# A decoder block on eight cores: the roots' rows turned ahead of the raw query, two weight products between the second and third turn and two behind x2's, fewer fills and nine more at the end

## The chip, the cores and the metric

The kernel is written for the engines of a Trainium2 chip by hand and runs on 8 cores of it, four on each die. The time is the device time of the slowest core in microseconds. No core waits for another; each computes its share from its own inputs. One core's engines are TensorE (PE in the rows), VectorE (DVE), ScalarE (ACT), GpSimd (POOL) and SyncE (SP), each with its own instruction stream, and they are tied together by semaphores alone. PEld is TensorE's weight load.

## What is computed

A block of a decoder over x of 4 batches, 256 tokens and 128 channels, in float32. Each of the 8 cores does 128 tokens of one batch (a half), with the keys and values of all 256. Cut to what matters:

```python
def reference(x, ctx, ...):
    n = layernorm(x)
    q, k, v = split(n @ w_qkv)                       # 8 heads of 16
    scores = q @ k.T / 4 masked causal               # 256 keys
    scores += head_scales * (q[:3] . dirs) * (k[:3] . dirs)
    x = x + (softmax(scores) @ v) @ w_out
    n = layernorm(x)                                 # cross attention, one head
    p = softmax((n @ Wq + bq) @ (ctx @ Wk + bk).T)   # 1601 context rows of 64
    x = x + p @ (ctx @ Wv + bv)
    n = layernorm(x)                                 # 8 experts, 2 of them weighed in, and a shared one
    moe = sum_e share_e * (gelu(n @ up_e + up_b_e) @ down_e + down_b_e) + shared expert
    return x + moe / (max|moe| + eps)
```

## The kernel before

Each engine's program is one straight list of instructions in `decoder_half`, so the order of work on an engine is the order in which the code is written, and a wait holds everything behind it on that engine. There are 8 PSUM banks of 512 float32 columns; `bank(n, lo, hi)` is a slice of one. Products in float32 appear as two MATMUL rows each, turns (a transpose against the identity) as one.

TensorE's list, as far as the change touches it:

- 31 fills (`WARM_START`; a fill is a 128x128 bf16 product of ones whose result nobody reads, made by `busy`, line 397), then the turns of the centred x of the own and the other half (line 413), and the first mask product (`mask`, line 408; a mask opens a head's score bank).
- q_raw from the own half (line 419), which waits for ScalarE's copy of the turned x (xcT). Then `turned_column` twice (line 402): the two columns of rstd (1/standard deviation of each token, from GpSimd's power, line 337) spread as rows over a bank, which ScalarE copies to `root`. Then k (line 425) and a mask, then q = geo x q_raw (line 429), which waits for ScalarE's copy of q_raw, two masks, and the values v (line 435), two products.
- `WARM_KEYS` = 3 fills, and the scores of heads 0, 2, 4, 6 (line 441), which wait for VectorE's k (line 796, from k's bank and root) and q (line 790, two of them). Four masks, the scores of heads 1, 3, 5, 7, and `WARM_SCORES` = 4 fills; the last of them signals the scores of the last heads.
- VectorE takes maxima (lines 803, 807), ScalarE eight exponentials (line 679) in the order of the heads. Turn n (`turned(n)`, line 465, two transposes) waits for exponential n. Its banks are `turned_bank[n // 2]`, a pair of heads in each; VectorE copies the first three pairs (line 813) and ScalarE the last two heads. `sum_heads` (line 472) multiplies the turned probabilities with v once the copy of their pair is there.
- Behind turn 2: four products of weights alone, wout (line 494), w2 (line 495) and the two one-column products of b2 (lines 496 and 497), the last of which signals `weights_filled`. ScalarE copies wout, and later w2 and b2, to SBUF.
- After the attention: x1 and x2c (lines 521, 522), from which ScalarE takes the sum of squares and VectorE copies x2cT (line 832); wv, a product of weights alone (line 523), copied by ScalarE; qx (line 526), which waits for w2 and x2cT; a small product (line 528), `WARM_WAIT` = 1 fill, the turned rstd column (line 402), which waits for wv's copy and for rstd; a small product and `WARM_QUERY` = 9 fills; then the context scores (line 539), which wait for VectorE's qx (lines 836 and 838: qx_raw times the turned column, plus b2).
- Cross attention and experts follow. The last product (line 622) adds the experts' sum; VectorE scales the result and SyncE stores it.

ScalarE's order there: the copies of xcT, q_raw, root, v; the exponentials; the two probsT copies; wout, rdenT, w2, b2; the squares; wv, qx_raw, c_parts.

## Time and profile before

| | |
|---|---|
| median of 3 runs | 49.49 us (49.38 to 54.58) |
| profiled execution | 49.68 us |
| its span, slowest core (core 1) | 47.8 us |
| spans of the other cores | 47.2 to 47.6 us |
| PE busy | 43.4 us, 91% of the span |
| DVE, ACT, POOL busy | 25.4, 25.2, 7.8 us |
| granted TensorE clock | 0.990 to 1.000 of full |

The span goes from the first to the last instruction of a core; 1.9 us of the execution lie outside of it. Busy times of TensorE come from matmuls whose ends are modelled and that overlap: a row's start is exact, and its duration has a drain of some 0.17 us in it, in which the next product already runs. The granted clock reads 1.00 also where the starts of the fills are twice as far apart as later, so the level at which the array runs (1.2 or 2.4 GHz) is read from those starts.

### The profile page before, as it was taken

What the parts mean: (1) busy time and instruction counts of PE and PEld (TensorE: products, weight loads), DVE (VectorE), ACT (ScalarE), POOL (GpSimd) and SP (SyncE); (2) the same over time, 40 slices, a digit from 0 to 9 for tenths busy, and PEclk for the clock granted to TensorE, in tenths of its full rate; (3) what the DMA queues carried; (4) which work ended last, traced back from release to release, by engine and by line L of the source; (5) the groups of instructions that cost most, each with busy time, mean ns of one, the idle gap of its engine ahead of it and who ended that gap; (6) DMA issues with size and microseconds to landing.
All of it is one profiled execution on the core that took longest, in us unless ns stands there. A gap on an engine that the chain in (4) does not pass through costs nothing.

```text
span 47.8 us, 1054 instructions; the slowest of 8 cores (47.2 to 47.8 us)
## 1 busy us (share of the span) xinstructions
PE 43.4 (91%) x376; PEld 36.4 (76%) x376; DVE 25.4 (53%) x84; ACT 25.2 (53%) x89; POOL 7.8 (16%) x24
## 2 busy tenths in 40 slices
PE   3999999999999978999999999999999999999400
PEld 3996787569655967475777889999999999999200
DVE  3155525798580224398934312917899453277430
ACT  0670243599728151059748832199999947620000
POOL 1926300000000043023800031390000000000000
PEclk9999999999999999999999999999999999999997
DMA  0587899999999997998994000000000000000001
GB/s 0 112 226 61 256 292 277 332 282 319 298 339 339 363 323 235 299 265 245 350 350 178 41 0 0 7 7 0 0 0 0 0 0 0 0 14 0 0 0 55
DMA packets 2021, 7.01 MB, mean 147 GB/s; under 512 B 352, under 2 KB 1120, under 8 KB 1632
## 3 DMA queue, kind: packets, MB, share of 16 engines
q1 hardware_dynamic: 1728, 6.81, 48.0%
q10 hardware_dynamic: 288, 0.13, 1.0%
q8 instruction: 3, 0.05, 0.4%
q14 instruction: 2, 0.02, 0.1%
HBM read 6.88 MB, written 0.07 MB: 145 GB/s over the span
## 4 chain that ended last, share of the span: by engine, by line
PE 89%; DVE 4%; issue 1%; DVEq 0%
PE banks L606 18%; PE banks L617 17%; PE banks L397 9%; PE banks L465 5%; PE banks L559 5%; PE banks L566 5%; PE banks L472 4%; PE banks L539 4%; PE banks L441 3%; PE banks L408 2%; PE banks L402 2%; PE banks L478 2%; PE banks L419 2%; PE banks L413 1%; PE banks L425 1%
## 5 line engine op out<-in xcount | busy, mean ns | idle before, releaser
L617 PE MATMUL banks<-expert_in,hid 128*128 128x128 f32 x72 | 9.0, 275 | 0.0
L617 PEld LDWEIGHTS banks<-expert_in,hid 128*128 128x128 f32 x72 | 8.5, 192 | 0.0
L744 ACT ACTIVATE hid<-banks,ffn_in 128x128 f32<-128x128 f32 x28 | 7.6, 380 | 1.3 <-PE banks L606 1.3
L606 PE MATMUL banks<-x3T,expert_in 128*128 128x128 f32 x56 | 7.3, 276 | 0.0
L606 PEld LDWEIGHTS banks<-x3T,expert_in 128*128 128x128 f32 x56 | 6.7, 192 | 0.0
L397 PE MATMUL banks<-const-bfloat16-1.0 128*128 128x128 bf16 x51 | 5.4, 275 | 0.8 <-PEq L997 0.8
L397 PEld LDWEIGHTS banks<-const-bfloat16-1.0 128*128 128x128 bf16 x51 | 4.8, 130 | 1.1 <-issue 1.1
L337 POOL TENSOR_TENSOR rstd<-var_eps,minus_half 128x1 f32<-128x1 f32 (+1 forms) x3 | 1.9, 632 | 17.4 <-ACT squares L655 16.3
L917 DVE SCALAR_TENSOR_TENSOR acc<-banks,mix,acc 128x128 f32<-128x128 f32 x8 | 2.8, 351 | 3.2 <-PE banks L617 3.1
L679 ACT ACTIVATE probs<-banks,nmax 128x256 f32<-128x256 f32 x8 | 3.7, 475 | 0.6 <-DVE nmax L803 0.6
L744 ACT ACTIVATE hid<-pre,ffn_in 128x128 f32<-128x128 f32 x8 | 2.4, 388 | 1.3 <-DVE pre L879 1.3
L465 PE MATMUL banks<-ident,probs 128*128 128x128 f32 x16 | 2.8, 287 | 0.0
L913 DVE SCALAR_TENSOR_TENSOR acc<-down_b_in,mix,acc 128x128 f32<-128x128 f32 x7 | 2.5, 352 | 0.2
L559 PE MATMUL banks<-ident,cprobs 128*128 128x128 f32 x13 | 2.5, 294 | 0.0
L813 DVE COPY probsT<-banks 128x512 f32<-128x512 f32 x3 | 2.1, 688 | 0.9 <-PE banks L465 0.9
L700 ACT ACTIVATE cprobs<-banks,step_nmax 128x384 f32<-128x384 f32 x2 | 1.1, 576 | 2.5 <-DVE step_nmax L841 2.5
L566 PE MATMUL banks<-cprobsT,ctx_in 128*64 128x128 f32 x26 | 2.4, 284 | 0.0
L465 PEld LDWEIGHTS banks<-ident,probs 128*128 128x128 f32 x16 | 1.7, 146 | 0.7 <-issue 0.4
L606 PE MATMUL banks<-x3cT,expert_in 128*128 128x128 f32 x16 | 2.2, 281 | 0.0
L651 ACT ACT_TABLE_LOAD x1 | 1.3, 1283 | 1.6 <-PEq L997 1.6
L472 PE MATMUL banks<-probsT,v 128*32 128x128 f32 x32 | 2.1, 279 | 0.0
L606 PEld LDWEIGHTS banks<-x3cT,expert_in 128*128 128x128 f32 x16 | 1.9, 191 | 0.2 <-DVE x3cT L870 0.2
(171 smaller groups left out, 72.7 us busy)
## 6 DMA issues: line engine op xcount, KB each, us to landing
expert_in<-expert_w SPq DMA_DIRECT2D x3, 1536.0 KB, 15.6
down_b_in<-down_b SPq DMA_DIRECT2D x1, 576.0 KB, 17.6
cT<-ctxT SPq DMA_DIRECT2D x1, 448.0 KB, 6.4
ctx_in<-ctx SPq DMA_DIRECT2D x1, 416.0 KB, 7.7
cross_in<-cross_pack SPq DMA_DIRECT2D x1, 257.5 KB, 4.9
key_in<-key_pack SPq DMA_DIRECT2D x1, 129.0 KB, 2.7
x_in<-x_pack SPq DMA_DIRECT2D x1, 64.5 KB, 2.1
geo_in<-geo_pack ACTq DMA_DIRECT2D x1, 64.5 KB, 2.9
```

What stands on the lines that cost most here:

```text
L397: last = mm(to, ones, ones, start=True, stop=True)
L465: last = tr(to[:, t * P:(t + 1) * P], probs[:, ORDER[n], t * P:(t + 1) * P], ident[:])
L472: last = mm(heads_bank[rows, :], head_values(t, h), probsT[:, h, t * P:(t + 1) * P], start=(h % 2 == 0 and t == 0), stop=(h % 2 == 1 and t ...
L559: last = tr(bank(to, (i - a) * P, (i - a + 1) * P), cprobs[:, i * P:(i + 1) * P], ident[:])
L566: last = mm(to[half * KD:(half + 1) * KD, :], ctx_in[:, ORDER_KEYS[i], :], cprobsT[:, i, :], start=start and n < 2, stop=stop and n >= len ...
L606: last = mm(bank(e % 4, i * P, (i + 1) * P), up_in(e, i), x3T[:] if e >= RAW else x3cT[:], start=True, stop=True)
L617: last = mm(to, hid[:, e % 4, i, :], down_in(e, i), start=(i == 0), stop=(e < E and i == IT - 1))
L679: a.activation(probs[:, h, :], score(h), ACT.Exp, bias=nmax[:, n:n + 1], accum_out=den1[:, h:h + 1]).then_inc(probs_ready, 1)
L744: a.activation(hid[:, e % 4, i, :], pre[:, e, i, :] if e < RAW else bank(e % 4, i * P, (i + 1) * P), ACT.Gelu, bias=ff("up_b")[:, e * IT + ...
L813: return d.tensor_copy(probsT[:, one:other + 1:other - one, :], turned_bank[n].rearrange("p (a k) -> p a k", a=2))
L913: link(d.scalar_tensor_tensor(out=acc[:], in0=down_b_in[:, e, :], scalar=mix[:, e:e + 1], in1=so_far, op0=ALU.mult, op1=ALU.add))
L917: last = d.scalar_tensor_tensor(out=acc[:], in0=down_bank[e % 3], scalar=mix[:, e:e + 1], in1=acc[:], op0=ALU.mult, op1=ALU.add)
```

## The change

It does four things.

1. The two turned columns of rstd (the roots) are issued ahead of q_raw, in another bank (3 for 4), and ScalarE copies root ahead of q_raw. The wait for root's copy moves to the fourth mask, which writes that bank.
2. There is 1 fill for 3 ahead of the scores, and 3 for 4 behind them. Nine fills are added after the last product of TensorE's program, in bank 0.
3. wout and w2 are computed behind turn 1 and ahead of turn 2; the two products of b2 leave this place. The banks 1 and 2 change roles: pair 1 is turned in bank 2, the weight products go to bank 1.
4. The two products of b2 stand behind x2c's and ahead of wv's; their group waits for w2's copy, and ScalarE copies b2 behind wv. The turned rstd column behind qx waits for b2's copy in place of wv's.

```diff
-WARM_KEYS = 3
-WARM_SCORES = 4
+WARM_KEYS = 1
+WARM_SCORES = 3
+PAST_BLOCK = 9
...
-        root_bank, q_raw_bank, q_bank, k_bank = bank(4, T, 2 * T), bank(6, 0, P), bank(6, P, 2 * P), bank(7, 0, T)
+        root_bank, q_raw_bank, q_bank, k_bank = bank(3, T, 2 * T), bank(6, 0, P), bank(6, P, 2 * P), bank(7, 0, T)
...
-        turned_bank = [bank(0), bank(1), bank(3)]
+        turned_bank = [bank(0), bank(2), bank(3)]
...
-        heads_bank, rden_bank = bank(6, 0, P), bank(1, 0, P)
+        heads_bank, rden_bank = bank(6, 0, P), bank(2, 0, P)
...
-        wout_bank, w2_bank, b2_bank = bank(2, 0, V), bank(2, V, 2 * V), bank(2, 2 * V, 2 * V + 2)
+        wout_bank, w2_bank, b2_bank = bank(1, 0, V), bank(1, V, 2 * V), bank(1, 2 * V, 2 * V + 2)
...
-        wv_bank, x2_bank = bank(1, 2 * P, 2 * P + V), bank(5, 0, V + 1)
+        wv_bank, x2_bank = bank(1, 3 * P - 1, 4 * P), bank(5, 0, V + 1)
...
             mask(0)
+            pe.wait_ge(rstd_ready, 1)
+            turned_column(root_bank[:, 0:P], rstd[:, 0, 0:1])
+            turned_column(root_bank[:, P:T], rstd[:, 0, 1:2]).then_inc(root_turned, 1)
             pe.wait_ge(key_loaded, 16)
             pe.wait_ge(own_ready, 1)
             mm(q_raw_bank, kf("wq"), xcT[:, 0:P], start=True, stop=True).then_inc(q_raw_filled, 1)
-
-            pe.wait_ge(rstd_ready, 1)
-            turned_column(root_bank[:, 0:P], rstd[:, 0, 0:1])
-            turned_column(root_bank[:, P:T], rstd[:, 0, 1:2]).then_inc(root_turned, 1)
...
             mask(4)
+
+            pe.wait_ge(root_ready, 1)
             mask(6)
-            pe.wait_ge(root_ready, 1)
...
             turned(0)
             turned(1)
-            turned(2)
...
             mm(wout_bank, cf("woutT"), centre[:], start=True, stop=True)
-            mm(w2_bank, cf("wqT"), cf("wkT_twice_bk"), start=True, stop=True)
-            mm(b2_bank[:, 0:1], cf("wkT_twice_bk")[:, 0:P], cf("bq"), start=True, stop=True)
-            mm(b2_bank[:, 1:2], centre[:, 1:V], cf("bv"), start=True, stop=True).then_inc(weights_filled, 1)
+            mm(w2_bank, cf("wqT"), cf("wkT_twice_bk"), start=True, stop=True).then_inc(weights_filled, 1)
+            turned(2)
             turned(3)
...
             mm(x2c_bank, wout[:, 1:V], oT[:], start=False, stop=True).then_inc(x2c_filled, 1)
+
+            pe.wait_ge(w2_ready, 1)
+            mm(b2_bank[:, 0:1], cf("wkT_twice_bk")[:, 0:P], cf("bq"), start=True, stop=True)
+            mm(b2_bank[:, 1:2], centre[:, 1:V], cf("bv"), start=True, stop=True)
             mm(wv_bank, cf("wvT_twice"), centre[:], start=True, stop=True).then_inc(wv_filled, 1)
-            pe.wait_ge(w2_ready, 1)
             pe.wait_ge(x2cT_ready, 1)
...
-            pe.wait_ge(wv_ready, 1)
+            pe.wait_ge(b2_ready, 1)
             pe.wait_ge(rstd_ready, 2)
...
+            busy(bank(0, 0, P), PAST_BLOCK)
...
+            act.wait_ge(root_turned, 1)
+            copy(root[:], root_bank).then_inc(root_ready, 1)
             act.wait_ge(q_raw_filled, 1)
             copy(q_raw[:], q_raw_bank).then_inc(q_raw_ready, 1)
-            act.wait_ge(root_turned, 1)
-            copy(root[:], root_bank).then_inc(root_ready, 1)
...
-            copy(b2[:], b2_bank).then_inc(b2_ready, 1)
             act.wait_ge(x1_filled, 1)
             sum_squares(1, x1_bank)
             act.wait_ge(wv_filled, 1)
             copy(wv[:], wv_bank).then_inc(wv_ready, 1)
+            copy(b2[:], b2_bank).then_inc(b2_ready, 1)
```

**TensorE from behind the first mask to the first scores.** Before (masks and identb are a mask product, rstd the roots, xcT 128x128 q_raw, xcT 128x256 k, q_raw with geo the q product, wv_in the values, const the fills, k with q the scores):

```order
L419 MATMUL banks<-xcT,key_in 128x128 [waits own_ready,key_loaded]
L402 MATMUL banks<-ident,rstd 128x128 [waits rstd_ready]
L402 MATMUL banks<-ident,rstd 128x128
L425 MATMUL banks<-xcT,key_in 128x256 [waits other_ready]
L408 MATMUL banks<-masks,identb 128x256
L429 MATMUL banks<-q_raw,geo 128x128 [waits q_raw_ready,geo_ready]
L408 MATMUL banks<-masks,identb 128x256 x2
L435 MATMUL banks<-wv_in,xcT 128x128 [waits wv_loaded,root_ready]
L435 MATMUL banks<-wv_in,xcT 128x128
L397 MATMUL banks<-const-bfloat16-1.0 128x128 x3
L441 MATMUL banks<-k,q 128x256 [waits k_ready,q_ready]
```

Now:

```order
L403 MATMUL banks<-ident,rstd 128x128 [waits rstd_ready]
L403 MATMUL banks<-ident,rstd 128x128
L423 MATMUL banks<-xcT,key_in 128x128 [waits own_ready,key_loaded]
L425 MATMUL banks<-xcT,key_in 128x256 [waits other_ready]
L409 MATMUL banks<-masks,identb 128x256
L429 MATMUL banks<-q_raw,geo 128x128 [waits q_raw_ready,geo_ready]
L409 MATMUL banks<-masks,identb 128x256
L409 MATMUL banks<-masks,identb 128x256 [waits root_ready]
L436 MATMUL banks<-wv_in,xcT 128x128 [waits wv_loaded]
L436 MATMUL banks<-wv_in,xcT 128x128
L398 MATMUL banks<-const-bfloat16-1.0 128x128
L442 MATMUL banks<-k,q 128x256 [waits k_ready,q_ready]
```

The roots stand ahead of q_raw and k directly behind it; one fill is left ahead of the scores.

**TensorE from behind turn 1 to turn 3.** Before (two rows with probs are one turn, first turn 2 and then turn 3, whose second row is left out before; 128x129 with centre is wout, the other 128x129 w2, the 128x1 ones are b2's):

```order
L465 MATMUL banks<-ident,probs 128x128 [waits probs_ready]
L465 MATMUL banks<-ident,probs 128x128
L494 MATMUL banks<-centre,cross_in 128x129 [waits centre_ready,cross_loaded]
L495 MATMUL banks<-cross_in 128x129
L496 MATMUL banks<-cross_in 128x1
L497 MATMUL banks<-cross_in,centre 128x1
L465 MATMUL banks<-ident,probs 128x128 [waits probs_ready]
```

Now:

```order
L494 MATMUL banks<-centre,cross_in 128x129 [waits centre_ready,cross_loaded]
L495 MATMUL banks<-cross_in 128x129
L466 MATMUL banks<-ident,probs 128x128 [waits probs_ready]
L466 MATMUL banks<-ident,probs 128x128
L466 MATMUL banks<-ident,probs 128x128 [waits probs_ready]
L466 MATMUL banks<-ident,probs 128x128
```

Two weight products stand ahead of turn 2, the third turn in order, and none between turns 2 and 3, where four stood.

**TensorE from x2c's product to the turned rstd column.** Before (oT with wout is x2c, centre with cross_in 128x129 is wv, x2cT with w is qx):

```order
L522 MATMUL banks<-oT,wout 128x128
L523 MATMUL banks<-centre,cross_in 128x129
L526 MATMUL banks<-x2cT,w 128x128 [waits x2cT_ready,w2_ready]
L528 MATMUL banks<-cross_in 128x1
L397 MATMUL banks<-const-bfloat16-1.0 128x128
L402 MATMUL banks<-ident,rstd 128x128 [waits rstd_ready,wv_ready]
L534 MATMUL banks<-w,x2cT 128x1
```

Now:

```order
L521 MATMUL banks<-oT,wout 128x128
L524 MATMUL banks<-cross_in 128x1 [waits w2_ready]
L525 MATMUL banks<-cross_in,centre 128x1
L526 MATMUL banks<-centre,cross_in 128x129
L528 MATMUL banks<-x2cT,w 128x128 [waits x2cT_ready]
L530 MATMUL banks<-cross_in 128x1
L398 MATMUL banks<-const-bfloat16-1.0 128x128
L403 MATMUL banks<-ident,rstd 128x128 [waits rstd_ready,b2_ready]
L536 MATMUL banks<-w,x2cT 128x1
```

b2's two products are ahead of wv's, and the column waits for b2's copy, which ScalarE makes behind wv's where it stood behind w2's.

## Rows read from the trace of the kernel before

**Rows 1.** The cores: span, mean granted clock

```profile
core 0: 47.2 us, clock 1.000
core 1: 47.8 us, clock 0.994
```

**Rows 2.** Timeline, core 1, start: start us, us, engine, line, what, count

```profile
0.76 3.47 PE L397 MATMUL banks<-const-bfloat16-1.0 128*128 128x128 bf16 x31 [0.76 <-PEq L997]
```

**Rows 3.** Timeline, core 1, TensorE from the first mask to the first scores

```profile
4.65 0.42 PE L408 MATMUL banks<-masks,identb 128*128 128x256 bf16 x1
5.10 0.77 PE L419 MATMUL banks<-xcT,key_in 128*128 128x128 f32 x2
5.66 0.63 PE L402 MATMUL banks<-ident,rstd 128*128 128x128 f32 x2
6.09 0.70 PE L425 MATMUL banks<-xcT,key_in 128*128 128x256 f32 x2
...
6.74 0.39 PE L429 MATMUL banks<-q_raw,geo 128*128 128x128 f32 x2
...
7.62 0.34 PE L397 MATMUL banks<-const-bfloat16-1.0 128*128 128x128 bf16 x3
7.89 0.71 PE L441 MATMUL banks<-k,q 32*128 32x256 f32 x8
```

**Rows 4.** Timeline, core 0, TensorE over the same stretch

```profile
5.07 0.46 PE L419 MATMUL banks<-xcT,key_in 128*128 128x128 f32 x2
...
6.12 0.39 PE L429 MATMUL banks<-q_raw,geo 128*128 128x128 f32 x2
...
7.28 0.71 PE L441 MATMUL banks<-k,q 32*128 32x256 f32 x8
```

**Rows 5.** Timeline, core 1, the other engines over the same stretch

```profile
4.01 0.79 POOL L337 TENSOR_TENSOR rstd<-var_eps,minus_half 128x2 f32<-128x2 f32 x1 [1.09 <-DVE var_eps L774]
...
5.90 0.28 ACT L651 ACTIVATE q_raw<-banks 128x128 f32<-128x128 f32 x1 [0.95 <-PE banks L419]
...
7.27 0.60 DVE L790 SCALAR_TENSOR_TENSOR q<-banks,key_in,root 128x128 f32<-128x128 f32 x2
```

**Rows 6.** Timeline, core 1, TensorE: turns, weight products, first sum of heads

```profile
9.97 1.10 PE L465 MATMUL banks<-ident,probs 128*128 128x128 f32 x6
...
11.35 0.28 PE L496 MATMUL banks<-cross_in 128*128 128x1 f32 x2
...
11.72 0.63 PE L465 MATMUL banks<-ident,probs 128*128 128x128 f32 x4
12.28 0.63 PE L472 MATMUL banks<-probsT,v 128*32 128x128 f32 x8
```

**Rows 7.** Timeline, core 1, exponentials one and four, VectorE's first pair copy

```profile
9.08 0.47 ACT L679 ACTIVATE probs<-banks,nmax 128x256 f32<-128x256 f32 x1 [0.56 <-DVE nmax L803]
...
10.83 0.20 ACT L679 ACTIVATION_READ_ACCUMULATOR probs<-banks,nmax 128x1 f32 x1
...
11.09 0.68 DVE L813 COPY probsT<-banks 128x512 f32<-128x512 f32 x1
```

**Rows 8.** Timeline, core 1, ScalarE's w2 and b2, TensorE around qx

```profile
15.02 0.27 ACT L651 ACTIVATE w<-banks 128x129 f32<-128x129 f32 x1
15.18 0.18 ACT L651 ACTIVATE b<-banks 128x2 f32<-128x2 f32 x1
...
16.56 0.39 PE L523 MATMUL banks<-centre,cross_in 128*128 128x129 f32 x2
...
17.20 0.46 PE L526 MATMUL banks<-x2cT,w 128*128 128x128 f32 x2 [0.25 <-DVE x2cT L832]
...
17.75 0.29 PE L402 MATMUL banks<-ident,rstd 128*128 128x128 f32 x1
```

**Rows 9.** Timeline, core 1, the end: last product, the store's issue

```profile
44.34 0.39 PE L622 MATMUL banks<-acc,ident 128*128 128x128 f32 x2
...
45.85 0.35 SPq L319 DMA_DIRECT2D out<-y  x1
```

## The prediction

> **What bounds the kernel now.** I first read the spans of the cores, since the slowest core is the time. Core 1 takes 47.8 us and core 0 takes 47.2 [rows 1]. The timelines of TensorE place the whole difference: both cores start q_raw at 5.07 to 5.10, but the first score product starts at 7.28 on core 0 and at 7.89 on core 1, 0.61 later [rows 3, 4]. From there the two run alike. The reason is TensorE's clock. The 31 fills take 3.47 us, 112 ns each for 128 columns [rows 2], which is the 1.2 GHz level; three fills at 7.62 take 0.34 with one drain of 0.22 in it, 56 to 60 ns each [rows 3], the 2.4 GHz level. On core 1 the clock rises at about 6.3 us: the two passes of k are 6.09 to 6.79, one slow and one fast. On core 0 it is up before the q product.
>
> Then I followed TensorE and what it waits for, since an edit is worth something only where it is waited for. There are three such places.
>
> - To the first score product, TensorE's own queue decides: the fills start at 7.62, three take 0.17 of array time, and the scores start 0.10 behind them, at 7.89. VectorE's first q would have let it start at about 7.75: q's pair starts at 7.27 and one takes 0.34 (the pair is 0.60) [rows 3, 5].
> - From the scores on, ScalarE's eight exponentials run without a gap. The first starts at 9.08, 1.19 behind the scores, and one is finished every 0.455; the fourth's sum is there at 11.03 [rows 7]. The turn of head three could start 0.1 behind that but starts at 11.72, because the four weight products are ahead of it [rows 6]. Here TensorE is late, and stays late: the first sum of heads is at 12.28, though VectorE's copy of the first pair, which it needs, ended at 11.77 [rows 6, 7].
> - Behind x2's product TensorE waits 0.25 for x2cT and starts qx at 17.20 [rows 8]. The wait covers the wv product at 16.56.
>
> **Part 1, the roots ahead of q_raw.** rstd is ready at 4.80 (4.01 + 0.79) [rows 5]. The mask ahead of it holds the array from 4.65 for 256 slow columns, 0.21, to 4.87, and q_raw starts only at 5.10 as it needs xcT. The roots fit into this hole. The pair takes 0.43 slow (5.66 to 6.09) and q_raw 0.56 (5.10 to 5.66) [rows 3]. So on core 1: roots 4.90, q_raw 5.33, k 5.89 in place of 6.09. That is 0.20 for k, but not for q: q_raw is finished 0.23 later than now, its copy ends near 6.41 in place of 6.18 [rows 5], and q's product can start 0.14 to 0.2 behind it, at 6.55 to 6.6. TensorE itself gets there at 6.63 (k's rest and a mask), in place of 6.74. I take **0.11** on core 1. On core 0 the same reckoning gives roots 4.90, q_raw about 5.22 (the rise helps), its copy behind root's copy on ScalarE, 5.69 to 5.97, and q's product at 6.11 against 6.12 now [rows 4]: **0**. Bounds: 0.20 if q_raw's copy is no bound, and a loss of 0.1 if ScalarE's root copy, now ahead, holds q_raw back.
>
> **Part 2, two fills fewer ahead of the scores.** 2 x 0.056 = **0.11**, as TensorE decides the start. Part 1 and 2 together put the scores at 7.67 on core 1 and 7.17 on core 0. VectorE's q would allow 7.65 and 7.10, so it is now almost even: the bound below is 0, if q becomes the later one. The values of v are copied at the same time as before or 0.1 earlier; the fifth mask, which waits for them, then stands ready within 0.03 of them.
>
> **Part 3, one fill fewer behind the scores.** The first turn starts at 9.97, its exponential is through at 9.66 (11.03 less three times 0.455), so a fill could give 0.056 here, but turn one waits for the second exponential anyway [rows 6, 7]. **0**.
>
> **Part 4, the weight products.** The two that stay (0.22 each, as wv's 0.39 less a drain of 0.17 [rows 8]) go between turns one and two. Six turn products span 1.10 there, of which 6 x 0.11 and a drain are work and about 0.25 is idle [rows 6]. The other two go away from here: 11.35 to 11.72, 0.37. In core 1's times of today, shifted by nothing: turn one is through at 10.43, the products at 10.87, turn two at 11.09, turn three starts at 11.14 as its exponential allows, turn four at 11.60 (fifth exponential 11.49), through at 11.82, and the first sum of heads at about 11.93, where VectorE's copy (11.09 + 0.68, and 0.11 to be seen) also lets it start. Against 12.28 that is **0.35**. What follows is TensorE's own order up to the last turn, for which the last exponential (12.86) is early enough; VectorE's and ScalarE's copies of turned heads wait for TensorE and move along. Bounds: 0.62 if nothing waited (0.37 + 0.25 of idle), 0.12 if the copy of the first pair came 0.23 later.
>
> **Part 5, the two products behind x2's.** They take 0.37 and stand ahead of wv's, which moves from 16.56 to about 16.92 and still is through at 17.14, before x2cT lets qx start at 17.20 [rows 8]. The cover is just long enough, with 0.06 left. But wv is filled at 17.31 in place of 16.95, ScalarE copies wv from 17.34, then b2 from 17.50 (one copy starts 0.16 behind the other [rows 8]) to 17.68; qx_raw's copy, queued behind them, would start at 17.69 anyway. The turned rstd column now waits for b2: 17.68 and about 0.14 to be seen make 17.84 in place of 17.75. VectorE's product for qx waits for this column, and the nine fills behind it have slack. **Loss 0.09.** Bounds: 0, if b2 is no later than now's column, and 0.3, if the two products take twice as long and push qx, the copies and the column.
>
> The Trainium skill (TensorE: Matmul & The Clock Gate, LDWEIGHTS) has a weight load take its columns over 1.2 GHz, 107 ns for 128, however few columns the product has; by an estimate from it the four loads of the two one-column products are 0.43, and wv would be 0.06 later, the loss 0.15. The row has 0.37 for the same four, and the trace decides.
>
> **Part 6, nine fills at the end.** The last product starts at 44.34 and the output leaves at 45.85 [rows 9]. Nine fills take 0.5 and end near 45.1, while VectorE works on another bank: 0 for the span. Uncovered, it would be 0.5. The other banks change no shape and no count: 0.
>
> **Sum.** Core 1: 0.11 + 0.11 + 0.35 - 0.09 = 0.48. Core 0: 0.11 + 0.35 - 0.09 = 0.37. Core 1 stays the slowest, and 47.8 becomes 47.3. The profiled execution took 49.68 as a whole, so 49.20. The median of the three runs shown is 0.19 below it, 49.01 by the same saving. I take 49.1. Everything later is a chain of TensorE's own work that only starts earlier; the inputs are there.
>
> **Rivals.**
> - *The gain between the turns is not passed on* (VectorE's pair copies or the last exponentials become the bound). For it: copy one and copy two today start 0.40 and 0.46 after a wait, so this engine has little else to do, but the first copy is already as early as the maxima allow. Against: 0.11 between the two conditions at worst. Part 4 is then 0.12: 49.3 to 49.4.
> - *b2's path costs 0.3*: ScalarE does wv, b2 and qx_raw in a row, and the column comes at 18.05. Against: the rows have 0.06 to spare. 49.3 to 49.4.
> - *No change*: parts 1 and 2 fall to q's product on VectorE, and one of the above comes as well: 49.4 to 49.6.
> - *More than forecast*: nothing of part 5 is paid, part 4 is 0.5: 48.8.
> - *Slower than before, through the clock.* There are fewer fills where the clock has just risen, and the rows price a late rise: core 1's from q_raw to the scores takes 0.58 more than core 0's (2.79 against 2.21) for a rise some 1.2 us later. If the rise on the slowest core came 1 us later than today, the 0.48 is gone; and each microsecond of TensorE's work that falls back to 1.2 GHz costs one more, so 0.5 us of such work takes the gain, and 2 us (the stretch from q's product to the scores, 1.15, and about as much behind it) would give 49.2 + 2.0 = 51.2. Against: the 31 fills ahead of the rise stay, the roots close the hole at 4.87, and more idle time than two fills is nowhere added. The Trainium skill (TensorE: Matmul & The Clock Gate, Part 1) says that the array starts throttled, is released by sustained activity and throttled again by idleness; the slow 31 fills and the fast later ones agree.
>
> **How the numbers follow.** Forecast (48.95 to 49.3) 0.55; turns not passed on 0.12; b2's path 0.12; no change 0.08; more 0.07; slower by the clock 0.06 (of which a third beyond 2%). The range 48.7 to 49.6 holds all but the last and tails of the others. 2% of 49.49 is 0.99, about what a measurement of this kernel can tell from no change; only unforeseen extras reach 48.5: faster 0.03, within 0.94, slower 0.03.
>
> **What the new profile would show.** Roots' turned columns at about 4.9 and the scores at 7.2 where the clock is early; the first sum of heads about 2.85 behind the first exponential's start, in place of 3.2; qx's first wait shorter than 0.1; the rstd column behind b2's copy by 0.14, and 0.64 behind qx's start in place of 0.55. The forecast is wrong if the first sum of heads is no closer to the exponentials, if qx waits for TensorE's own queue, or if fills on the slowest core still are 112 ns each after the scores.

## The result and the profile after

The changed kernel is 1.1% faster: median 49.22 us (48.8 to 49.45) against 49.77 us, 20 runs each; the ratio is 0.9894 with a 95% interval of 0.9867 to 0.9922, which is 0.39 to 0.66 us. That lies within what was forecast (0.37 to 0.48 off, 49.1 us, range 48.7 to 49.6) and below the 2% at which a verdict of faster would be given. Two of the 20 runs of the kernel before, 51.58 and 54.58 us, fell into a slower state, and the ratio leaves them out.

| | before | after |
|---|---|---|
| profiled execution | 49.68 us | 49.02 us |
| span of the slowest core | 47.8 us (core 1) | 47.2 us (core 5) |
| PE busy | 43.4 us | 43.5 us |

The two profiled executions are 0.66 us apart, which is more than the stretches below account for. The slowest core before, core 1, has its clock rise 1.65 behind the first mask. The slowest one after, core 5, has it rise 0.45 behind the mask and is last because its mask starts late (4.99). The comparisons below therefore go by stretches between starts on TensorE of one core. Behind the scores these are the same on all eight cores to 0.01 us, which makes a difference of 0.05 us readable where the time itself is not known to better than about 0.15. The moment of the rise is read from the starts as well: passes of 128 float32 columns stand 0.21 apart at the low level of the clock and 0.11 at the high one, and the first that are closer than 0.21 give it to some 0.05. The spans after, one row of each die (columns as in [rows 1]):

```profile
core 1: 46.8 us, clock 1.000
core 5: 47.2 us, clock 1.000
```

TensorE from the first mask to the scores, core 5 (start, duration, engine, line, what, count), the counterpart of [rows 3, 4]. Line numbers have shifted by one to four: L409 is a mask, L403 the roots, L423 q_raw, L425 k, L429 q, L398 fills, L442 the scores.

```profile
4.99 0.42 PE L409 MATMUL banks<-masks,identb 128*128 128x256 bf16 x1
5.20 0.51 PE L403 MATMUL banks<-ident,rstd 128*128 128x128 f32 x2
5.55 0.39 PE L423 MATMUL banks<-xcT,key_in 128*128 128x128 f32 x2
5.77 0.60 PE L425 MATMUL banks<-xcT,key_in 128*128 128x256 f32 x2
...
6.45 0.46 PE L429 MATMUL banks<-q_raw,geo 128*128 128x128 f32 x2
...
7.41 0.22 PE L398 MATMUL banks<-const-bfloat16-1.0 128*128 128x128 bf16 x1
7.56 0.71 PE L442 MATMUL banks<-k,q 32*128 32x256 f32 x8
```

The mask and k on core 0 of the kernel before, which [rows 4] leave out:

```profile
4.62 0.42 PE L408 MATMUL banks<-masks,identb 128*128 128x256 bf16 x1
...
5.58 0.60 PE L425 MATMUL banks<-xcT,key_in 128*128 128x256 f32 x2
```

The roots start 0.21 behind the mask, into the hole, and k 0.78 behind it in place of 0.96 on core 0 before. But q's product starts 1.46 behind the mask, hardly earlier than the 1.50 of [rows 4], and takes 0.46 where it took 0.39. The scores are 2.57 behind the mask; core 0 before had 2.66. The clock rose on core 0 0.60 behind the mask, 0.15 later than here, so this is not yet what the roots are worth; equal cores are compared under "The roots behind q_raw again".

ScalarE on the same core (L655 is the copy helper):

```profile
5.75 0.38 ACT L655 ACTIVATE root<-banks 128x256 f32<-128x256 f32 x1 [0.45 <-PE banks L403]
6.03 0.27 ACT L655 ACTIVATE q_raw<-banks 128x128 f32<-128x128 f32 x1
```

q_raw's bank is full at 5.94 (5.55 + 0.39), and its copy starts 0.09 later, behind root's. It ends at 6.30 and q's product follows 0.15 after that: q waits for q_raw, while TensorE stands still.

The attention on core 5, the counterpart of [rows 6, 7]: TensorE, then ScalarE's first exponential and VectorE's two pair copies.

```profile
10.10 0.39 PE L494 MATMUL banks<-centre,cross_in 128*128 128x129 f32 x2
...
10.54 1.10 PE L466 MATMUL banks<-ident,probs 128*128 128x128 f32 x6
11.57 0.63 PE L473 MATMUL banks<-probsT,v 128*32 128x128 f32 x8
```

```profile
8.75 0.47 ACT L683 ACTIVATE probs<-banks,nmax 128x256 f32<-128x256 f32 x1 [0.45 <-DVE nmax L807]
```

```profile
10.76 1.27 DVE L817 COPY probsT<-banks 128x512 f32<-128x512 f32 x2
```

The first exponential is 1.19 behind the scores, as before. The first sum of heads is 2.82 behind it, in place of 3.20, and 4.01 behind the scores in place of 4.39. VectorE's first two copies now follow each other without the 0.40 of waiting between them, and the first sum starts 0.14 behind the end of the first copy (10.76 + 0.68), so it is this copy that the sum now waits for.

Behind x2c on core 5, the counterpart of [rows 8]: TensorE, and ScalarE.

```profile
15.62 0.39 PE L521 MATMUL banks<-oT,wout 128*128 128x128 f32 x2
...
16.21 0.47 PE L526 MATMUL banks<-centre,cross_in 128*128 128x129 f32 x2
16.52 0.39 PE L528 MATMUL banks<-x2cT,w 128*128 128x128 f32 x2
...
17.11 0.32 PE L403 MATMUL banks<-ident,rstd 128*128 128x128 f32 x1
...
18.30 1.74 PE L541 MATMUL banks<-cT,qx 64*128 64x384 f32 x8 [0.20 <-DVE qx L842]
```

```profile
16.72 0.28 ACT L655 ACTIVATE wv<-banks 128x129 f32<-128x129 f32 x1 [0.53 <-PE banks L526]
16.89 0.17 ACT L655 ACTIVATE b<-banks 128x2 f32<-128x2 f32 x1
16.95 0.28 ACT L655 ACTIVATE qx_raw<-banks 128x128 f32<-128x128 f32 x1
```

qx no longer waits for x2cT (its row has no wait any more); it stands behind TensorE's own products and starts 0.90 behind x2c in place of 0.87. TensorE's weight loads (PEld) show what its queue is made of there:

```profile
15.74 0.30 PEld L524 LDWEIGHTS banks<-cross_in 128*128 128x128 f32 x2
...
16.41 0.30 PEld L528 LDWEIGHTS banks<-x2cT,w 128*128 128x128 f32 x2
```

Six loads, four of b2's products and two of wv's, start from 15.74 on and qx's follow at 16.41, 0.11 each. The rstd column starts 0.59 behind qx in place of 0.55, 0.05 behind the end of b2's copy. The context scores are 2.68 behind x2c in place of 2.58.

The end on core 5, the counterpart of [rows 9]:

```profile
43.94 0.69 PE L398 MATMUL banks<-const-bfloat16-1.0 128*128 128x128 bf16 x9
...
45.23 0.35 SPq L320 DMA_DIRECT2D out<-y  x1
```

The nine fills are over 0.6 before the store is issued, and the stretch from the context scores to the store is 26.93, as before (26.94).

### The profile page after: what moved, and what is told of

Same layout as the page of the kernel before. It is cut to its first block, busy times and chain, and to the rows that moved or that the text cites. A ratio compares the mean times of both kernels' runs of the same rounds, so it can differ in the third digit from the quotient of the medians.

```text
span 47.1 us, 1064 instructions; the slowest of 8 cores (46.7 to 47.2 us)
## 1 busy us (share of the span) xinstructions
PE 43.5 (92%) x382; PEld 36.3 (77%) x382; DVE 25.3 (54%) x84; ACT 25.0 (53%) x89; POOL 7.8 (16%) x24
## 4 chain that ended last, share of the span: by engine, by line
PE 90%; DVE 3%; issue 1%; DVEq 0%
PE banks L608 18%; PE banks L619 17%; PE banks L398 9%; PE banks L466 5%; PE banks L561 5%; PE banks L568 5%; PE banks L473 4%; PE banks L541 4%; PE banks L442 3%; PE banks L403 3%; PE banks L409 2%; PE banks L479 2%; PE banks L414 1%; PE banks L598 1%; PE banks L436 1%
## 5 line engine op out<-in xcount | busy, mean ns | idle before, releaser
L398 PE MATMUL banks<-const-bfloat16-1.0 128*128 128x128 bf16 x57 | 6.0, 271 | 0.8 <-PEq L1001 0.8
L398 PEld LDWEIGHTS banks<-const-bfloat16-1.0 128*128 128x128 bf16 x57 | 5.2, 129 | 1.1 <-issue 1.1
```

Of the source, the lines that this page charges most:

```text
L398: last = mm(to, ones, ones, start=True, stop=True)
```

## The experiments

The table gives stretches in us, read from the starts on all cores of a kernel's profiled execution; a difference of two starts can be 0.01 off. "Mask to scores" depends on when a core's clock rises; it is given for the lowest and the highest of the eight cores, and since the rise falls differently in each execution, these two can't be compared from row to row. The last three are the same on all cores.

| kernel | mask to scores, lowest / highest core | q's product to scores | scores to first sum | x2c to context scores | context scores to store |
|---|---|---|---|---|---|
| before | 2.66 / 3.24 | 1.16 | 4.39 | 2.58 | 26.94 |
| after | 2.49 / 2.83 | 1.11 | 4.01 | 2.68 | 26.94 |
| roots alone | 2.74 / 3.32 | 1.23 (late clock 1.16) | 4.39 | 2.58 | 26.94 |
| two fills fewer alone | 2.55 / 3.27 | 1.04 | 4.39 | 2.57 | 26.94 |
| products alone | 2.70 / 3.36 | 1.15 | 4.01 | 2.68 | 26.94 |
| after, no fills at the end | 2.52 / 3.14 | 1.11 (late clock 1.04) | 4.02 | 2.67 | 26.94 |
| after, roots behind q_raw | 2.55 / 3.24 | 1.04 | 4.02 | 2.68 | 26.94 |
| after, b2 ahead of turn two | 2.66 / 3.17 | 1.11 (late clock 1.03) | 4.14 | 2.58 | 26.94 |

### The roots alone

```diff
             mask(0)
+            pe.wait_ge(rstd_ready, 1)
+            turned_column(root_bank[:, 0:P], rstd[:, 0, 0:1])
+            turned_column(root_bank[:, P:T], rstd[:, 0, 1:2]).then_inc(root_turned, 1)
             pe.wait_ge(key_loaded, 16)
...
-            pe.wait_ge(rstd_ready, 1)
-            turned_column(root_bank[:, 0:P], rstd[:, 0, 0:1])
-            turned_column(root_bank[:, P:T], rstd[:, 0, 1:2]).then_inc(root_turned, 1)
```

(and bank 3 for root, root's copy ahead of q_raw's, the wait at the fourth mask)

> The kernel before with the roots ahead of q_raw alone (bank 3, root's copy ahead of q_raw's on ScalarE, the fourth mask waits for it). Read per core: from the first mask's start to the first score product, 2.66 us before on the cores whose clock is up early and 3.24 on core 1. Theory 1 (q's product waits for q_raw's copy, so k gains and q does not): k starts 0.10 to 0.20 earlier after the mask, q's product starts within 0.06 of before and then needs 0.06 more for its weights, so early cores stay at 2.6 to 2.7, a core with a late rise falls by 0.1 or less per unit of lateness. Theory 2 (TensorE's queue is the bound all through and the filled hole of 0.2 is gained in full): 2.46 on the early cores. From the scores on nothing changes: 4.39 to the first sum of heads.

Measured: 49.62 us in a single execution, beside 49.7. TensorE on core 5, whose clock rises during the roots:

```profile
4.67 0.42 PE L408 MATMUL banks<-masks,identb 128*128 128x256 bf16 x1
4.89 0.56 PE L402 MATMUL banks<-ident,rstd 128*128 128x128 f32 x2
...
6.18 0.46 PE L428 MATMUL banks<-q_raw,geo 128*128 128x128 f32 x2
...
7.41 0.71 PE L441 MATMUL banks<-k,q 32*128 32x256 f32 x8
```

Theory 1 holds, and more harshly than the forecast had it. On this core q's product starts 1.51 behind the mask, as before, and the scores 1.23 behind it in place of 1.16: 2.74 for 2.66. Four other cores have 2.78 or 2.79. The difference is a product that waits and so loads its weights in the open, with nothing else on the array:

```profile
6.15 0.30 PEld L428 LDWEIGHTS banks<-q_raw,geo 128*128 128x128 f32 x2 [0.33 <-issue]
```

The mask ahead of it had started at 5.94. The two passes of the product then start 0.18 apart in place of 0.11, which is the 0.07. On core 5 of the kernel before the same load starts together with the mask ahead of it (6.11), and the pair takes 0.39. On the three slow cores q_raw is there when TensorE gets to q, the weights are loaded under the mask again, and the stretch stays 1.16.

### Two fills fewer alone

```diff
-WARM_KEYS = 3
+WARM_KEYS = 1
```

> The kernel before with one fill for three ahead of the scores, nothing else. Theory 1 (TensorE's own queue sets the scores' start, VectorE's q has 0.1 to spare): the scores start 0.11 to 0.12 earlier after q's product (1.04 for 1.16), and 4.39 behind them stays. Theory 2 (VectorE's q is the bound as soon as a fill goes): 1.12 or more for 1.16. Rival on the clock: fewer fills let the clock fall, then the weight and turn products after the scores stand 0.22 us apart where they now stand 0.11 apart.

Measured: 49.74 us in a single execution; the rows decide. On core 5:

```profile
5.92 0.39 PE L429 MATMUL banks<-q_raw,geo 128*128 128x128 f32 x2
...
6.96 0.71 PE L441 MATMUL banks<-k,q 32*128 32x256 f32 x8
```

1.04 for 1.16 on all eight cores: the two fills are worth 0.12, on the path in full. Nothing behind the scores is slower, so the clock does not miss them.

### The product moves alone

```diff
             turned(1)
-            turned(2)
...
+            turned(2)
             turned(3)
...
+            mm(b2_bank[:, 0:1], cf("wkT_twice_bk")[:, 0:P], cf("bq"), start=True, stop=True)
+            mm(b2_bank[:, 1:2], centre[:, 1:V], cf("bv"), start=True, stop=True)
             mm(wv_bank, cf("wvT_twice"), centre[:], start=True, stop=True).then_inc(wv_filled, 1)
```

(all of the change but the roots and the fills)

> The kernel before with the moves of the four weight products alone (with their banks and b2's copy behind wv's), roots and all fills as before. Theory 1: from the scores to the first sum of heads 4.02 for 4.39, from x2c to the context scores 2.68 for 2.58, in all 0.27 less than before, ratio 0.994 to 0.995. Theory 2 (most of the change's 1.1% comes from the roots and the fills): the same two stretches, but a ratio not to be told from 1.000.

Measured: ratio 0.9931 (0.9901 to 0.9961), and 4.01 and 2.68 on every core. Theory 1 holds: 0.38 gained between the scores and the first sum, 0.10 lost behind x2c, 0.28 in all, which is 0.6% of 49.7 and agrees with the ratio.

### Without the fills at the end

```diff
-            busy(bank(0, 0, P), PAST_BLOCK)
```

> The changed kernel without its nine fills at the end. Theory 1 (they lie beside VectorE's last four operations and the store): the stretch from the last product to the store's issue stays 1.4 to 1.5 us, ratio to the kernel before 0.989 as with them, within the interval. Theory 2 (they bring something outside of what the rows show, for the next start or the end): a ratio of 0.994 or more, 0.5% worse than with them. Theory 3 (they cost something): 0.985.

Measured: ratio 0.9897 (0.9859 to 0.9934), 0.9894 with them. The stretch to the store is 26.94 or 26.95 without and 26.94 with them. They neither cost nor bring anything that these runs can tell.

### No fill ahead of the scores

```diff
-WARM_KEYS = 1
...
-            busy(bank(5, 0, P), WARM_KEYS)
```

> The changed kernel with no fill ahead of the scores. Theory 1 (VectorE's first q is the next bound, 0.03 to 0.07 behind the fill): the scores start 1.11 behind q's product as now, or at most 0.04 earlier. Theory 2 (TensorE's queue is still the bound): 1.05, a whole fill earlier.

Measured: 49.2 us in a single execution. The stretch from q's product to the scores is 1.05 or 1.06 for 1.11 where the clock is early, 0.98 for 1.04 where it is late. Theory 1 falls: the last fill was on the path too, and VectorE's q is not the next bound. The prediction had VectorE's q ready 0.02 (late clock) to 0.07 (early clock) ahead of the last fill's end; on late cores it is ready at least 0.06 ahead.

### b2's products ahead of turn two

```diff
             mm(wout_bank, cf("woutT"), centre[:], start=True, stop=True)
-            mm(w2_bank, cf("wqT"), cf("wkT_twice_bk"), start=True, stop=True).then_inc(weights_filled, 1)
+            mm(w2_bank, cf("wqT"), cf("wkT_twice_bk"), start=True, stop=True)
+            mm(b2_bank[:, 0:1], cf("wkT_twice_bk")[:, 0:P], cf("bq"), start=True, stop=True)
+            mm(b2_bank[:, 1:2], centre[:, 1:V], cf("bv"), start=True, stop=True).then_inc(weights_filled, 1)
             turned(2)
```

(behind x2c all is as in the kernel before; wv, in the same bank, also waits for b2's copy)

> The changed kernel, but with b2's two products beside wout's and w2's between turns one and two, b2 copied behind w2, and the rstd column waiting for wv's copy as before. So the queue behind x2c is the one of the kernel before, and all four products stand ahead of the third turn. Theory 1 (the gain came from starting the products in TensorE's idle time ahead of the third turn; the first sum of heads is bound by the fifth exponential and VectorE's first pair copy): scores to first sum 4.02 to 4.10, x2c to context scores back to 2.58, so 0 to 0.1 us faster than the changed kernel, ratio 0.987 to 0.989. Theory 2 (the gain came from taking b2's 0.37 out of this stretch): scores to first sum 4.3 to 4.4, ratio 0.994.

Measured: ratio 0.9911 (0.9878 to 0.9944). On core 2:

```profile
10.09 0.28 PE L496 MATMUL banks<-cross_in 128*128 128x1 f32 x2
10.23 0.36 PE L497 MATMUL banks<-cross_in,centre 128*128 128x1 f32 x2
10.45 0.85 PE L466 MATMUL banks<-ident,probs 128*128 128x128 f32 x6
11.24 0.63 PE L473 MATMUL banks<-probsT,v 128*32 128x128 f32 x8
```

Theory 2 falls: all four products may stand in this part and the first sum still comes at 4.14 in place of 4.39. So two thirds of the gain, 0.25, came from doing the products before turn two, in time in which TensorE waited for the exponentials, and 0.12 from taking b2 out. Six turns now take 0.85 with no idle time among them. Theory 1's 4.02 to 4.10 was a little too good, and so was its ratio, 0.987 to 0.989. The 0.10 behind x2c is back, so this and the change are worth the same within 0.03.

### The rstd column in a bank of its own

```diff
-        x2c_bank, qx_bank, qx_rstd_bank = bank(3, 0, P), bank(3, P, 2 * P), bank(1, 0, P)
+        x2c_bank, qx_bank, qx_rstd_bank = bank(3, 0, P), bank(3, P, 2 * P), bank(2, P, 2 * P)
...
-            pe.wait_ge(b2_ready, 1)
             pe.wait_ge(rstd_ready, 2)
```

> The changed kernel, but the turned rstd column goes to bank 2, which no weight product uses, and waits for rstd alone, not for b2's copy. Theory 1 (of the 0.10 lost behind x2c, 0.03 is qx waiting for TensorE's own queue and the rest is the column's wait for b2's copy): qx still starts 0.89 behind x2c, the column 0.52 to 0.55 behind qx in place of 0.59, x2c to the context scores 2.60 to 2.63 in place of 2.68. Theory 2 (qx_raw's copy, third in ScalarE's queue, is the bound): 2.66 to 2.68 although the column comes earlier.

Measured: 49.19 us in a single execution. On core 7:

```profile
15.90 0.39 PE L521 MATMUL banks<-oT,wout 128*128 128x128 f32 x2
...
16.80 0.39 PE L528 MATMUL banks<-x2cT,w 128*128 128x128 f32 x2
...
17.23 0.32 PE L403 MATMUL banks<-ident,rstd 128*128 128x128 f32 x1
...
18.42 0.92 PE L540 MATMUL banks<-cT,qx 64*128 64x384 f32 x4 [0.20 <-DVE qx L841]
```

The column starts 0.43 behind qx and the context scores 2.52 behind x2c (2.51 on other cores): 0.16 less than in the changed kernel and 0.06 less than before the change. Theory 2 falls, and theory 1 was too careful. In the changed kernel it was the wait for b2's copy that held the column back: on core 5 rstd is done at 16.90, b2's copy at 17.06, and the column starts at 17.11. In the kernel before, the weight copy was no bound. Its core 1 has

```profile
16.98 0.28 ACT L651 ACTIVATE wv<-banks 128x129 f32<-128x129 f32 x1
```

```profile
17.05 0.56 POOL L337 TENSOR_TENSOR rstd<-var_eps,minus_half 128x1 f32<-128x1 f32 x1 [11.87 <-ACT squares L655]
```

so wv's copy ended at 17.26 and rstd at 17.61, ahead of a column at 17.75 [rows 8]. That the run is 0.06 ahead of the kernel before has another source: qx's pair, which no longer waits, takes 0.39 for 0.46, while qx starts only 0.03 later. How much of the rest comes from the one wait fewer is not shown.

### The roots behind q_raw again

```diff
-            pe.wait_ge(rstd_ready, 1)
-            turned_column(root_bank[:, 0:P], rstd[:, 0, 0:1])
-            turned_column(root_bank[:, P:T], rstd[:, 0, 1:2]).then_inc(root_turned, 1)
             pe.wait_ge(key_loaded, 16)
```

(they return behind q_raw, with their bank, root's copy and its wait; the rest of the change stays)

> The changed kernel with the roots behind q_raw again. Theory 1 (the roots give nothing where the clock is up early and 0.05 to 0.1 on the slowest core): from the mask to the scores 2.54 on early cores, against 2.49 to 2.57 now, and 3.1 on a late one; ratio 0.989 to 0.991. Theory 2 (they carry 0.2 us of the change's gain): 0.993 or more.

Measured: ratio 0.9924 (0.9885 to 0.9964); 0.9894 with the roots ahead. The two intervals overlap, so the ratios don't decide. The lowest and highest cores don't either, as their clocks rose at different moments. What decides are cores with the same rise, in kernels with one fill ahead of the scores; times are behind the first mask:

| clock rises | scores, roots behind q_raw | scores, roots ahead |
|---|---|---|
| 0.59 to 0.61 | 2.55 | 2.65, 2.66 |
| 0.83 and 0.84 | 2.72 | 2.75 |
| 1.08 and 1.09 | 2.84 (2.96 with three fills, less 0.12) | 2.83 |
| 1.44 and 1.47 | 3.02 | 2.90 |
| 1.90 and 2.00 | 3.24 | 3.14 |

The last line is core 7 of this run and core 3 of the changed kernel without its last fills:

```profile
4.63 0.42 PE L409 MATMUL banks<-masks,identb 128*128 128x256 bf16 x1
...
6.07 0.82 PE L426 MATMUL banks<-xcT,key_in 128*128 128x256 f32 x2
...
7.87 0.71 PE L442 MATMUL banks<-k,q 32*128 32x256 f32 x8
```

```profile
4.69 0.42 PE L408 MATMUL banks<-masks,identb 128*128 128x256 bf16 x1
...
5.38 0.64 PE L422 MATMUL banks<-xcT,key_in 128*128 128x128 f32 x2
5.81 1.03 PE L424 MATMUL banks<-xcT,key_in 128*128 128x256 f32 x2
...
7.83 0.71 PE L441 MATMUL banks<-k,q 32*128 32x256 f32 x8
```

So the roots ahead cost 0.10 where the clock rises 0.6 behind the mask, are worth nothing at 1.1, and give 0.12 at 1.4 to 1.5. In the last line they give 0.10 although the rise is 0.10 later there; as the same kernel has 3.01 for a rise at 1.75 and 3.14 for one at 2.00, half a microsecond for each microsecond by which the rise is later, the gain at an equal rise is some 0.15, an estimate. Theory 1 had nothing on early cores, where 0.10 is lost, and 0.05 to 0.1 on the slowest, where it is more; the 0.2 of theory 2 is not reached. As the time is that of the slowest core, mostly a late one, the balance is on the side of the gain. How large it is in the time stays open; the two ratios differ by 0.15 us, less than their intervals.

### Twenty fills at the start

```diff
-WARM_START = 31
+WARM_START = 20
```

> The changed kernel with 20 fills for 31 at the start, so TensorE idles about 1.1 us ahead of the first turn. Prices the rival on the clock. Theory 1 (the 31 fills before the rise are what keep it early): on several cores the products up to the scores or behind them are at 1.2 GHz, the first mask to the scores takes 3.0 us or more there, and the slowest core's span is 0.5 to 1.5 us over 47.2. Theory 2 (the rise does not depend on them): 2.5 to 2.8 on all cores, span 47.1 to 47.4.

Measured: 50.94 us in a single execution, spans 48.1 to 49.2. On core 1:

```profile
0.76 2.29 PE L398 MATMUL banks<-const-bfloat16-1.0 128*128 128x128 bf16 x20 [0.76 <-PEq L1001]
4.18 0.45 PE L414 MATMUL banks<-ident,x_ext 128*128 128x128 f32 x1 [1.13 <-DVE x_ext L781]
...
4.64 0.42 PE L409 MATMUL banks<-masks,identb 128*128 128x256 bf16 x1
...
8.78 0.77 PE L442 MATMUL banks<-k,q 32*128 32x256 f32 x8
```

Theory 1 holds. With 1.13 idle ahead of the first turn no core is at 2.4 GHz before the value products, the mask to the scores takes 3.79 to 4.14 on all eight, and on two the low level lasts beyond the first scores. The rival that would have made the change slower has this price, 1.3 us and more; the change kept all 31 fills, and in its own profiled execution no clock rises later than 1.08 behind the mask.

### Root copied by VectorE, and the first combination

```diff
-            act.wait_ge(root_turned, 1)
-            copy(root[:], root_bank).then_inc(root_ready, 1)
...
+            dve.wait_ge(root_turned, 1)
+            d.tensor_copy(root[:], root_bank).then_inc(root_ready, 1)
```

> The changed kernel with root copied by VectorE in place of ScalarE, so that q_raw's copy has no copy ahead of it on ScalarE. Theory 1 (on cores with an early clock the root copy holds q_raw's copy back by about 0.06, on late ones it doesn't): mask to q's product 1.32 to 1.50 in place of 1.38 to 1.57 on early cores, 2.1 unchanged on the latest; q's product to the scores 1.11 stays. Theory 2 (q_raw itself is the bound, root's copy never in its way): 1.38 to 1.57 and 2.1, no change. Rival on VectorE: its root copy pushes k and q, then q's product to the scores is 1.15 or more.

Measured: 49.62 us in a single execution, spans up to 47.8. Mask to q's product is 1.41 to 1.60 on the early cores, a range that shows no gain. At an equal rise there is one, of 0.05: two cores whose clock is up before the mask and that nothing else holds up (5 and 7) have 1.51, and their like in the changed kernel (cores 2 and 4) 1.56. It is a thin sample, but by it root's copy did stand in the way of q_raw's there, as theory 1 has it. But the stretch from the context scores to the store is 27.31 on all eight cores in place of 26.94, and the place is some 23 us behind the edit. The row where it is lost, VectorE on core 5, and the same in the changed kernel below it:

```profile
28.61 0.29 DVE L878 SCALAR_TENSOR_TENSOR x3T<-x3cT,banks 128x128 f32<-128x128 f32 x1 [2.07 <-PE banks L403]
```

```profile
28.70 0.29 DVE L878 SCALAR_TENSOR_TENSOR x3T<-x3cT,banks 128x128 f32<-128x128 f32 x1 [1.66 <-PE banks L403]
```

The turned column that x3T needs starts at 27.81 in the one and at 28.32 in the other, so x3T comes 0.80 behind it in place of 0.38. Its other operand, x3cT, is VectorE's own and was done 2 us earlier. The next expert products wait for x3T.

The combination took this edit in too, with the column's bank and no fills ahead of the scores or at the end:

> The changed kernel with the rstd column in a bank of its own (no wait for b2), root copied by VectorE, no fill ahead of the scores and none at the end. If the parts add up: q's product to the scores 1.05 for 1.11, x2c to the context scores 2.60 to 2.63 for 2.68, together 0.11 to 0.13 off on every core, the ratio to the kernel before 0.987 against 0.989 to 0.990 for the changed kernel. If the column or VectorE's root copy brings nothing: 0.989.

Measured: ratio 0.992 (0.989 to 0.9949). 2.51 and 1.05 are there as expected, and 27.31 takes both back.

### The combination without it

```diff
-WARM_KEYS = 1
-PAST_BLOCK = 9
...
-        x2c_bank, qx_bank, qx_rstd_bank = bank(3, 0, P), bank(3, P, 2 * P), bank(1, 0, P)
+        x2c_bank, qx_bank, qx_rstd_bank = bank(3, 0, P), bank(3, P, 2 * P), bank(2, P, 2 * P)
...
-            pe.wait_ge(b2_ready, 1)
             pe.wait_ge(rstd_ready, 2)
```

> The changed kernel with two edits on TensorE's list alone, VectorE's list untouched: the rstd column in a bank of its own, waiting for rstd alone, and no fill ahead of the scores (nor at the end). Theory 1 (the 0.37 that VectorE's root copy cost stands at the x3T product and comes from the longer list on VectorE, the other edits add up): q's product to the scores 1.05 on cores with an early clock, x2c to the context scores 2.51, context scores to the store back to 26.94, in all 0.22 less than the changed kernel on every core, ratio to the kernel before 0.984 to 0.987. Theory 2 (the 0.37 comes from the column's bank or the missing fill): context scores to the store 27.31, ratio 0.992.

Measured: median 48.98 us against 49.84, ratio 0.9821 (0.9803 to 0.984). The rows have 1.05 (late 0.98), 2.51 and 26.94: theory 1 holds, and the interval lies a little below the ratio expected. This kernel beats both, by 0.9 us against the kernel before. Its slowest core, with a late clock, has 3.11 from the mask to the scores.

## Why the prediction came out as it did, step by step

**The bound.** TensorE's list at three places, each with its own wait: right. The stretches between these places hardly move, and so each term could be read by itself: the first sum to x2c is 4.05 or 4.06 in every kernel, and the context scores to the store 26.93 to 26.95 in all but the two in which VectorE copies root.

**Part 1, the roots (forecast 0.11 late, 0 early).** The mechanism was right: TensorE's own queue sets q on a late core, and q_raw's copy sets it on an early one. Both sizes missed, mostly for one reason. A product that waits loads its weights in the open, and the sum left this out. On a late core the gain was 0.12 to some 0.15: q_raw, which waits for xcT in the kernel before and takes 0.56 there [rows 3], takes 0.43 behind the roots (5.38 to 5.81 on the late core shown), but the forecast moved it with its 0.56, so that k stands 1.12 behind the mask in place of 1.44, 0.32 earlier and not 0.20. On an early core it is q that now waits, 0.07 more for its pair, and root's copy holds q_raw's back by 0.05; the loss was 0.10 at an equal rise where 0 was forecast, the size of the loss that was named as the bound.

**Part 2, two fills (forecast 0.11).** Right: 0.12. What was wrong is the reckoning beside it, that VectorE's q would now be almost even. A further fill taken away gives 0.06 more.

**Part 3, a fill behind the scores (forecast 0).** Not tried alone. The first exponential starts 1.19 behind the scores with three fills as with four, and nothing else waits there.

**Part 4, the weight products (forecast 0.35).** Right: 0.38. The condition named for the first sum, VectorE's pair copy and the fifth exponential at about the same time, is what the rows show. With all four products ahead of turn two it is TensorE again, 0.12 later.

**Part 5, b2 behind x2c (forecast a loss of 0.09).** The measured 0.10 is close in part by luck, as three terms were off and cancel. 0.03 of it is qx, which the forecast had 0.06 in hand: it took b2's two products at the 0.37 between the starts of the rows, but wv's pair behind them then takes 0.47 for 0.39, and by the weight loads, 0.11 apart, the four cost 0.45. The estimate of 0.43 for four weight loads, from the Trainium skill (TensorE: Matmul & The Clock Gate, LDWEIGHTS), was the nearer one. The column starts 0.05 behind the end of b2's copy and not 0.14, so 0.59 behind qx and not 0.64; it is 0.07 later behind x2c than before, of which 0.04 stand behind qx. And 0.03 come between the column and the context scores (1.19 for 1.16), where the forecast had nothing; the column's own row is 0.32 for 0.29. What the forecast did not see either is how cheap the cure was: with a bank of its own the column no longer waits for a copy, which gives 0.16.

**Part 6, nine fills at the end (forecast 0).** Right, within the interval of both ratios.

**The sum.** Forecast 0.48 on a late core and 0.37 on an early one. By the rows a late core has gained 0.12 to 0.15, 0.12, 0.38, less 0.10, which is 0.52 to 0.55. One whose clock rises 0.6 behind the mask has the fills' 0.12 and the roots' loss of 0.10 against each other, and so about 0.30. The measured 0.39 to 0.66 agrees with the late core, which mostly sets the time. Its forecast was right in its waits and short by some 0.05 in the roots; that core 1 stays the slowest was no more than this execution's lot.

**The rivals.** That the turns' gain is not passed on fell (4.01). b2's path at 0.3 fell (0.10). *No change* fell, as the interval of the ratio ends at 0.9922, and *more than forecast* fell, as part 5 was paid. The clock as a danger is real and priced at 1.3 us or more for eleven fills fewer at the start, but a few fills between products are not what keeps the clock up here.

## What to carry to other kernels

Before moving work, find the engine's idle time and the wait that ends it: two products of weights alone are free where TensorE waits for exponentials, the next two cost 0.12 there, and 0.1 behind a product whose result the next one needs. A wait put on a bank, here for the copy of a weight that has nothing to do with the operand, costs like a wait for the operand when it ends last (0.16 in the changed kernel), and a free bank is the cheap cure. A product that has waited costs 0.07 more than one that runs in a stream, so moving work can pay or cost twice. Fills are on the path wherever TensorE's own queue sets the next start; take them away one by one and read the stretch behind them, but keep those ahead of the clock's rise. And measure in stretches between starts when the whole time is noisier than the edit, on cores whose clock rises at the same moment.

## What was not expected of the hardware

- **A copy more on VectorE near the start cost 0.37 us some 23 us later**, at one instruction (x3T), on all eight cores, in both kernels that had it, where the engine went on waiting for 0.4 us longer than the same turned column had held it before. The two combinations differ in this edit alone, and one has 27.31, the other 26.94. A longer list on VectorE, or a shorter one on ScalarE, is what the edit makes; which, and by what mechanism, stays open.
- **A matmul pair that waited costs 0.07 more than one that did not**, 0.46 for 0.39 in its rows: its first weight load starts in the open, and its two passes start 0.18 apart in place of 0.11. This holds for q and qx alike. At the low level of the clock it is 0.13, 0.56 for 0.43 for q_raw.
- **When the clock rises is a core's own lot.** It read 2.66 to 3.24 from the mask to the scores in one execution of the kernel before. This spread of 0.6 us is larger than the whole change, and the slowest core is mostly the one with the latest rise, in the profiled executions of 11 of the 13 kernels with 31 fills at the start. The changed kernel's own is one of the two others. What makes the clock rise on a core at one moment or another is not shown.
